# A transformer layer pair on one core: expert products joined to an open second half, and the gates, rounding and transposes of the middle moved

## What was changed

In the tail, the second half of a sequence is done one step later than before, in two pieces of six matmuls with the transpose of the weighted z between them, and its accumulation is left open: the expert product of the second 256 columns is added to it in PSUM. The expert product of the first 256 columns goes to the bank of the first half once that has been read. The first half of the next sequence runs ahead of all this. The last sequence is stored second half first. The hidden transpose of sequence 7 goes by DMA like the others. In the loop, the third convolution writes to a bank of the gate products and is issued after the third chunk of b = 3. The gates and scales of sequences 2 to 7 are computed on GpSimd, except the reciprocal. Of the down weights, parts 2 and 4 are rounded on ScalarE, not on VectorE, and the absolute sum of part 3 is taken on VectorE, not on ScalarE. The transposes of x for sequence 2 are issued before the selected rows. Cut to its core (declarations of semaphores and some banks are left out):

```diff
--- before.py
+++ after.py
@@ -36,7 +36,6 @@
 KH = H // P
 KF = -(-F // P)
 FL = F - (KF - 1) * P
-HT_EARLY = 8
 M_KEPT = 2
 CHUNKS = [(0, 464), (464, 464), (928, 448)]
 NC = len(CHUNKS)
...
@@ -72,8 +71,8 @@
 Y_ORDER = (0, 1, 2, 4, 3, 5, 6, 7)
 HALF_H = H // 2
 HALF_Z = HALF_H + ZL
-DOWN_BY_ACT = (1, 3)
-SUMMED_BY_ACT = 4
+DOWN_BY_ACT = (1, 2, 3, 4)
+SUMMED_BY_ACT = 3
 def build(nc, x, head, w_gate_t, w_up_t, w_down_t, cond_w, w_base_t, b_base,
...
@@ -98,7 +95,7 @@
         bank_delta = [bank[2], bank[3], bank[6], bank[7]]
         bank_cb = [bank[4], bank[5], bank[4], bank[5]]
         bank_sel = bank[3]
-        bank_conv = [bank[6][:, 512 - NB:512], bank[4][:, 512 - NB:512], bank[2][:, 0:NB]]
+        bank_conv = [bank[6][:, 512 - NB:512], bank[4][:, 512 - NB:512], bank[4][:, 512 - NB:512]]
         bank_total = [bank[7][:, 0:KH], bank[7][:, 0:KH], bank[2][:, 0:len(DOWN_PARTS)]]
         bank_warm = bank[4]
...
@@ -415,12 +413,11 @@
             def transpose_h(b):
                 sp.wait_ge(hint_done, b + 1)
                 if b >= 1:
-                    sp.wait_ge(ht_done, ht_copies(b - 1))
+                    sp.wait_ge(ht_done, b - 1 + 1)
                 sp.dma_start(ht_i, h_i[:, b % 2, :], transpose=True).then_inc(ht_landed, 16)
             for b in range(NB):
-                if b < H_BY_DMA:
-                    transpose_h(b)
+                transpose_h(b)
                 if X_BY_DMA <= b + 3 < NB:
                     transpose_x(b + 3)
@@ -429,11 +426,12 @@
             for i, b in enumerate(Y_ORDER[:-1]):
                 sp.wait_ge(res_done, i + 1)
+                sp.wait_ge(y_added[1], i + 1)
                 sp.dma_start(out[b], xs[:, b, :]).then_inc(stored, 16)
             last = Y_ORDER[-1]
-            for half in range(2):
+            for half in (1, 0):
                 h = slice(half * HALF_H, (half + 1) * HALF_H)
-                sp.wait_ge(res_done, NB + half)
+                sp.wait_ge(*((res_done, NB) if half == 0 else (y_added[1], NB)))
                 sp.dma_start(out[last, :, h], xs[:, last, h]).then_inc(stored, 16)
             sp.wait_ge(stored, 16 * (NB + 1))
@@ -453,8 +451,30 @@
             pool.tensor_scalar(two_row[:], part[:], float(3 * ZC), 1.0, ALU.is_lt, ALU.add).then_inc(rows_done, 1)
+            steps = [0]
+            def chained(ins):
+                steps[0] += 1
+                ins.then_inc(pool_chain, 1)
+                pool.wait_ge(pool_chain, steps[0])
+            def x_scales(g):
+                o = slice(*GROUPS[g])
+                pool.wait_ge(ycond_done, g + 1)
+                chained(pool.tensor_scalar(gate[:, o], ytanh[:, o], 0.5, 0.5, ALU.mult, ALU.add))
+                pool.wait_ge(rmax_done, RMAX_STEPS[g])
+                chained(pool.tensor_tensor(arow[:, o], rmax[:, o], gate[:, o], ALU.mult))
+                pool.tensor_scalar(arow[:, o], arow[:, o], EPS, None, ALU.max).then_inc(arow_done, 1)
+                pool.wait_ge(arow_done, g)
+                pool.wait_ge(w127_done, 2)
+                pool.tensor_scalar(s_g[:, o], arow[:, o], w127[:, 0:1], None, ALU.mult)
+                pool.tensor_scalar(s_u[:, o], arow[:, o], w127[:, 1:2], None, ALU.mult)
+                pool.wait_ge(rec_done, g)
+                pool.tensor_scalar(qx[:, o], qx[:, o], QMAX, None, ALU.mult).then_inc(qx_done, 1)
+                pool.wait_ge(qx_done, g)
             def x_quantise(b):
-                pool.wait_ge(qx_done, 2 if b < GROUPS[2][0] else 3)
                 if b - 2 < X_BY_DMA:
                     pool.wait_ge(xt_ps, b - 1)
                 else:
@@ -466,12 +486,15 @@
                 pool.wait_ge(hscale_done, b + 1)
                 pool.tensor_scalar(s_d[:, b:b + 1], harow[:, b:b + 1], w127[:, 2:3], None, ALU.mult).then_inc(sd_done, 1)
+            x_scales(1)
             x_quantise(2)
             x_quantise(3)
             x_quantise(4)
-            pool.wait_ge(winv_done, 3)
+            pool.wait_ge(w127_done, 3)
             for b in range(NB):
                 residual_scale(b)
+                if b == 1:
+                    x_scales(2)
                 if 5 <= b + 4 < NB:
                     x_quantise(b + 4)
@@ -625,23 +648,10 @@
                                scale=hq[:, b:b + 1]).then_inc(hint_done, 1)
             def hidden_evacuate(b):
-                if b < H_BY_DMA:
-                    act.wait_ge(ht_landed, 16 * (b + 1))
-                    if b >= 2:
-                        act.wait_ge(down_ps, b - 1)
-                    act.activation(h_t[:, b % 2, :, :], ht_i, ACT.Copy).then_inc(ht_done, 1)
-                    return
-                for half, (j0, j1) in enumerate(((0, HT_EARLY), (HT_EARLY, KF - 1))):
-                    act.wait_ge(ht_ps, 2 * (b - H_BY_DMA) + half + 1)
-                    if half == 0:
-                        act.wait_ge(down_ps, b - 1)
-                    src = bank_hTi[half]
-                    if half == 1:
-                        act.activation(h_t[0:FL, b % 2, KF - 1, :], src[0:FL, (j1 - j0) * P:(j1 - j0 + 1) * P],
-                                       ACT.Copy).then_inc(ht_done, 1)
-                    act.activation(h_t[:, b % 2, j0:j1, :],
-                                   src[:, 0:(j1 - j0) * P].rearrange("p (j e) -> p j e", e=P),
-                                   ACT.Copy).then_inc(ht_done, 1)
+                act.wait_ge(ht_landed, 16 * (b + 1))
+                if b >= 2:
+                    act.wait_ge(down_ps, b - 1)
+                act.activation(h_t[:, b % 2, :, :], ht_i, ACT.Copy).then_inc(ht_done, 1)
             def x1_high(b):
                 act.wait_ge(x1t_ps, b + 1)
@@ -664,22 +674,22 @@
                     for k in range(M_KEPT, KH):
                         m_copy(k)
                 if b == 1:
+                    x_evacuate(2)
                     weight_sum_down(1)
                 if b == 3:
-                    conv_out(2)
                     act.wait_ge(ms_ps, 1)
                     act.activation(ms_h, bank_ms.rearrange("p (k c) -> p k c", k=KH),
                                    ACT.Copy).then_inc(msh_done, 1)
                 if b == 1:
                     silu_chunk(1, 2)
-                if 1 <= b < NB - 1:
+                if 2 <= b < NB - 1:
                     x_evacuate(b + 1)
                 if b == 1:
                     weight_sum_down(2)
-                    weight_sum_down(3)
                 if b == 0:
                     x_evacuate(1)
                 if b == 2:
+                    rounded_down(2)
                     rounded_down(3)
                 if b != 1:
                     silu_chunk(b, 2)
@@ -688,6 +698,7 @@
                     silu_chunk(1, 0)
                     weight_sum_down(0)
                 if b == 3:
+                    conv_out(2)
                     x1_high(0)
                 if b in (5, 6):
                     m_high(2 * (b - 5))
@@ -697,6 +708,8 @@
                     act.wait_ge(rows_done, 5)
                     act.activation(b_full[0:3 * ZC, :], b_full[0:3 * ZC, :], ACT.Copy,
                                    scale=two_row[0:3 * ZC, :]).then_inc(b_full_done, 1)
+                if b == 2:
+                    rounded_down(4)
                 if b >= 1:
                     hidden_evacuate(b - 1)
                 hidden_round(b)
@@ -718,23 +731,16 @@
             x1_high(5)
             exponentials(0)
             hidden_evacuate(7)
+            exponentials(1)
             zt_out(0)
-            exponentials(1)
             x1_high(6)
+            exponentials(2)
             zt_out(1)
-            exponentials(2)
             x1_high(7)
-            zt_out(2)
-            exponentials(4)
-            zt_out(4)
-            exponentials(3)
-            zt_out(3)
-            exponentials(5)
-            zt_out(5)
-            exponentials(6)
-            exponentials(7)
-            zt_out(6)
-            zt_out(7)
+            for b, done in zip(Y_ORDER[3:], Y_ORDER[2:]):
+                exponentials(b)
+                zt_out(done)
+            zt_out(Y_ORDER[-1])
...
@@ -809,7 +815,7 @@
                     pe.wait_ge(ld_band, 16)
                     pe.wait_ge(delta_done, KH)
                 if g == 2:
-                    pe.wait_ge(x1_done, 1)
+                    pe.wait_ge(silu_done, chunk_no(3, 1) + 1)
                 b0, b1 = GROUPS[g]
                 pe.matmul(bank_conv[g][:, 0:b1 - b0], band[:], ymean[:, b0:b1], start=True,
@@ -866,6 +872,8 @@
                     pe.wait_ge(silu_done, n - 1)
                 if n == 4:
                     pe.wait_ge(ycond_done, 2)
+                if n == chunk_no(4, 0):
+                    pe.wait_ge(ycond_done, 3)
                 for k in range(KH):
                     mm = pe.matmul(bank_g[n % 2][:, 0:w], xq_t[:, b % 2, k, :], tern_g[:, k, f0:f0 + w],
@@ -877,27 +885,12 @@
                                    start=(k == 0), stop=(k == KH - 1))
                 mm.then_inc(gu_ps, 1)
-            def hidden_transposes(b):
```

(172 more changed lines are left out.)

## The program it belongs to

```python
x = x + ffn_bitlinear(x * sigmoid(conv(mean(x))), w_gate, w_up, w_down)
h = x @ w_eff.T                       # w_eff: codebook values and a low-rank delta
y = h @ W_base.T + b_base
z = einsum(h, A[active])              # 4 experts of rank 8
alpha = softmax(log(prior) + h @ router.T + router_b)
x = x + y + einsum(z * alpha, B[active])
```

## Baseline

| what | value |
|---|---|
| time, median of 3 runs | 146.51 us (146.37 to 149.57) |
| the profiled execution: its own time, its span | 147.29 us, 145.5 us |
| PE busy (TensorE matmuls) | 130.7 us, 90% |
| DVE busy (VectorE) | 119.4 us, 82% |
| ACT busy (ScalarE) | 98.1 us, 67% |
| POOL busy (GpSimd) | 10.1 us, 7% |
| chain that ended last | PE 46%, issue 28%, DVE 11%, DMA 5% |

### One profiled run, no edit

The page is one execution under the profiler, slowest core; times in us unless marked ns, Lnnn a source line. Parts: engine busy times, 40 slices in busy tenths (PEclk is TensorE's granted clock), DMA queues, the critical chain, the costliest instruction groups (busy, mean ns, idle before and its releaser), DMA issues.

```text
span 145.5 us, 2306 instructions
## 1 busy us (share of the span) xinstructions
PE 130.7 (90%) x695; PEld 83.2 (57%) x695; DVE 119.4 (82%) x326; ACT 98.1 (67%) x165; POOL 10.1 (7%) x27
## 2 busy tenths in 40 slices
PE   6879999999789769979399999999999999999960
PEld 2245656663354326627255454554586969999940
DVE  2799899998999986999799939999997666866860
ACT  3799999997897999955267489897675513111210
POOL 6000000000000053000005200000000000000000
PEclk9999999999999977999999999999999999999999
DMA  5999999829900070711500907050500010111123
GB/s 159 334 395 419 421 421 404 319 26 373 381 20 0 0 135 5 137 30 28 99 0 7 147 21 135 0 99 2 104 0 2 0 72 5 72 72 72 72 106 114
DMA packets 20152, 18.96 MB, mean 130 GB/s; under 512 B 14150, under 2 KB 14534, under 8 KB 20140
## 3 DMA queue, kind: packets, MB, share of 16 engines
q1 hardware_dynamic: 20140, 18.82, 40.8%
HBM read 13.54 MB, written 2.10 MB: 107 GB/s over the span
## 4 chain that ended last, share of the span: by engine, by line
PE 46%; issue 28%; DVE 11%; DMA 5%; POOL 4%; ACT 2%; DVEq 0%; SPq 0%; POOLq 0%; ACTq 0%
PE bank L942 17%; PE bank L906 8%; PE bank L870 4%; PE bank L876 4%; PE bank L788 3%; PE bank L789 3%; DMA raw_gate<-raw_gate 3%; POOL head_sb L462 2%; DMA cond<-in_cond_w 2%; PE bank L799 2%; DVE masks L1110 2%; PE bank L917 2%; DVE cond L1098 1%; POOL s_d L467 1%; PE bank L747 1%
## 5 line engine op out<-in xcount | busy, mean ns | idle before, releaser
L942 PE MATMUL bank<-m_h,fr 128*128 128x292 f32 (+1 forms) x128 | 26.9, 298 | 0.0
L870 PE MATMUL bank<-tern_g,head_sb 128*128 128x464 bf16 (+1 forms) x96 | 23.4, 367 | 1.6 <-DVE tern_u L1172 0.8
L876 PE MATMUL bank<-tern_u,head_sb 128*128 128x464 bf16 (+1 forms) x96 | 23.3, 367 | 0.0
L906 PE MATMUL bank<-tern_d,delta 128*128 128x512 bf16 (+1 forms) x88 | 20.5, 379 | 1.0 <-DVE tern_d L1172 1.0
L942 PEld LDWEIGHTS bank<-m_h,fr 128*128 128x128 f32 x128 | 21.1, 189 | 0.3
L942 PE MATMUL bank<-m_l,fr 128*128 128x292 f32 (+1 forms) x64 | 18.5, 289 | 0.0
L1282 DVE TENSOR_TENSOR raw_gate<-bank,wbt 128x464 f32<-128x464 f32 (+1 forms) x24 | 15.1, 631 | 3.3 <-ACT wbt L617 3.0
L617 ACT ACTIVATE wbt<-bank,s_g 128x464 f32<-128x464 f32 (+1 forms) x24 | 14.9, 634 | 2.8 <-PE bank L870 2.7
L876 PEld LDWEIGHTS bank<-tern_u,head_sb 128*128 128x128 bf16 x96 | 9.6, 100 | 9.7 <-issue 0.9
L870 PEld LDWEIGHTS bank<-tern_g,head_sb 128*128 128x128 bf16 x96 | 9.2, 104 | 10.2 <-ACT head_sb L564 1.5
L624 ACT ACTIVATE raw_gate<-raw_gate,hq 128x1376 int16<-128x1376 f32 x8 | 11.5, 1438 | 4.9 <-DVE hq L1295 4.9
(11 more groups left out here) (149 smaller groups left out, 220.3 us busy)
## 6 DMA issues: line engine op xcount, KB each, us to landing
raw_gate<-in_w_gate_t SPq DMA_DIRECT2D x4, 688.0 KB, 8.3
raw_up<-in_w_up_t SPq DMA_DIRECT2D x4, 688.0 KB, 13.4
xs<-in_x SPq DMA_DIRECT2D x8, 256.0 KB, 13.2
out_x<-xs SPq DMA_DIRECT2D x7, 256.0 KB, 2.0
raw_down<-in_w_down_t SPq DMA_DIRECT2D x2, 768.0 KB, 5.3
cond<-in_cond_w SPq DMA_DIRECT2D x4, 256.0 KB, 4.4
wbt<-in_w_base_t SPq DMA_DIRECT2D x4, 256.0 KB, 10.2
raw_down<-in_w_down_t SPq DMA_DIRECT2D x2, 512.0 KB, 7.5
```

The source lines that it names most:

```text
L870: mm = pe.matmul(bank_g[n % 2][:, 0:w], xq_t[:, b % 2, k, :], tern_g[:, k, f0:f0 + w], start=(k == 0), stop=(k == KH - 1))
L876: mm = pe.matmul(bank_u[n % 2][:, 0:w], xq_t[:, b % 2, k, :], tern_u[:, k, f0:f0 + w], start=(k == 0), stop=(k == KH - 1))
L906: mm = pe.matmul(bank_down[:], h_t[0:rows, b % 2, j, :], tern_d[0:rows, j, :], start=(j == 0), stop=(j == KF - 1))
L942: mm = pe.matmul(dst, a[:, b, k, :], m[:, k, half, 0:w], start=(n == 0), stop=(n == 3 * KH - 1))
```

## Timing with the edit

Faster: a run takes 3.1% less time than it did.

The changed kernel takes 142.19 us (median of 4 runs, 141.76 to 142.5), the kernel before 146.97 us in the same rounds. The ratio is 0.9686, with a 95% interval of 0.9627 to 0.9744: about 4.6 us, or 3.1%, faster. The ratio leaves out slow runs, here one of the kernel before at 149.57 us that its median of 146.97 us includes. The profiled execution itself took 141.76 us, with a span of 140.0 us.

The account below looks back on a forecast made before the run. TensorE was taken as bound by its own work from about 73 us, VectorE setting the pace before; 2.0 us (convolution) plus 1 us (VectorE), with no net tail gain, made 3.0 us less: 143.6 us, range 142.0 to 145.5.

Parts of the forecast that it names:

- 3.0 us in the middle: Ahead of about 73 us: 2.0 us from the third convolution's gap plus 1 us net less on VectorE.
- nothing in the tail: Tail: 0.62 us of transposes and 0.7 us of waits for sums gained, set against a 1.3 us TensorE wait.
- The reading of the bottleneck: From about 73 us TensorE is never idle for long; before that, VectorE and the waits on it set the pace.
- The idle time before the third convolution: TensorE waits 2.33 us for sequence 0's residual; with the convolution behind the next chunk, 2.0 us counted as gained.
- The work taken off VectorE: Ahead of the first residual: part 2's rounding, two sets of gates and scales leave, one sum comes; 1 us less net.
- The forecast's way to a slower kernel: ScalarE's two added roundings delay the loop's hidden rows, only moving the gap; with the tail's stall, 147.0 us.
- The wait for the hidden rows in the tail: At the expert product: a 4.16 us transfer and its copy make TensorE wait 1.3 us.
- The end of the tail and the transposes: Waits for the sums of 0.44 and 0.25 us go, 0.7 us; eleven hidden transposes leave TensorE, 0.62 us.

Follow-up runs that it names:

- the middle alone: Kernel before, with convolution, gates and scales on GpSimd, roundings, sum and sequence 2's transposes of x as changed; tail and stores old: 142.48 us, ratio 0.9703.
- the tail alone: Changed kernel with convolution, gates, roundings, sums and transposes of x back in their old places; tail and last stores as changed: 146.49 us, ratio 0.9947.

## Review

### Why the prediction held, and where its steps missed

**The main cause.** The forecast was 143.6 us by 3.0 us in the middle and nothing in the tail; 142.19 us was measured, near the lower end of the range of 142.0 to 145.5 us. A gain of over 2%, which came, had been given a chance of 0.47, a little less than one within 2%. The main cause is the middle of the kernel: with the changes of the middle alone the kernel took 142.48 us, 0.9703 of the time before, and with those of the tail alone 146.49 us, 0.9947. Before, the tail's first matmul came at 106.09 us, with the middle changed at 103.07 (whole change) or 102.52 us (middle alone). Two things make it earlier: the first residual of the feed-forward layer starts 2.1 us earlier (70.71 to 68.57 us), because VectorE and ScalarE are done sooner ahead of it, and the third convolution no longer stands between that residual and TensorE's next work, which gives 0.6 to 1.5 us more.

**The reading of the bottleneck** was that TensorE is bound by nothing but its own work from 73 us on, and that the time is decided by how early this stretch begins. It held. From the first transposes of x1 to the tail's first matmul it took 32.8 us before, 32.5 us in the changed kernel and 32.9 us with the middle alone. With the middle changed and the tail old, the tail took the 35.4 us that it took before, only from an earlier start; and each of the three parts of the middle that was put back made the tail start later than in the changed kernel, by 1.2 to 2.7 us in the profiles.

**The idle time before the third convolution**, 2.33 us, of which 2.0 were counted. The mechanism was right, the size was most likely too large. With the convolution alone put back in its old place the kernel was 1.1 us slower (1.6 us by the medians), though TensorE again waited 2.08 us; this is uncertain by about 1 us, so the time alone does not rule out 2.0. From the residual to the first transposes of x1 it took 2.62 us before, 2.00 us in the changed kernel, whose clock was at half speed there, and 1.11 us with the middle alone, so 0.6 or 1.5 us were gained at that place. The forecast took TensorE's gap for the gain. With the gap gone TensorE comes to the transposes early and waits for VectorE: 0.66 us with the middle alone.

**The work taken off VectorE** was put at 1 us net. As work this was about right: ahead of the first residual VectorE gave up seven small steps for the gates and scales (1.29 us) and two roundings (0.75 and 0.47 us, of which the forecast named the first only), and took over the sum (1.22 us); of the small steps a reciprocal of 0.17 us stays, so it has 1.1 us less. But the residual came 2.1 us earlier. The step that was missed is ScalarE's queue. ScalarE was busy 9.91 of the 10 us from 50 to 60, and the forecast counted the sum, 1.06 us, as a load for VectorE only, not as what everything behind it in ScalarE's queue waits for. With the roundings and the sum put back, ScalarE's own first rounding of the down weights, for which VectorE waits, started 1.31 us later, the residual 1.50 us later, and the kernel was 1.2 us slower. The scale of the down weights was 1.07 us later too, but that alone costs nothing: between the kernel before and the kernel with the tail alone changed, which have the same middle, the scale differed by 0.97 us and the residual by the 0.2 us that were there ahead of it. With the gates and scales and the place of the transposes of x put back, ScalarE's rounding started 1.29 us later and the kernel was 1.5 us slower. In the kernel before it started 1.69 us later, not 2.6, so the two parts act on the same queue and their prices do not simply add.

So two sizes in the middle were off in opposite directions, the convolution too large and the work ahead of the residual too small, and that their sum of 3.0 us met the 3.0 us of the profiles is in part luck. In time the middle alone gave 4.4 us, with an interval of 3.1 to 5.6. The forecast's way to a slower kernel, that ScalarE's added roundings delay the hidden rows of the loop, did not come: in the profiles ScalarE copied the hidden rows at 53.10 us, where it had copied them at 54.80 us.

The Trainium skill, "Perfetto Trace Analysis", section "Optimizing Scalar/DVE Operations", says that with VectorE saturated it may pay to hand work to ScalarE or even GpSimd, and warns that GpSimd and VectorE share a port, so that a move between these two may bring nothing. The trace agrees with the first half. The second half did not show here: the steps moved write 1 to 3 elements for each partition, VectorE's products of up to 464 columns took 631 ns on average before and 630 ns after, and the one that ran beside the last of these steps, at 47.69 us, took 0.61 us.

**The wait for the hidden rows in the tail** was put at 1.3 us and cancelled the gain of the tail. This is the term of the tail that was mis-sized. The forecast took a transfer of 4.16 us, as one in the loop had; the one in the changed kernel took 3.49 us. It also left 0.9 us between the end of the copy and the end of the copy of z, which took 0.5 us (110.57 to 111.11). ScalarE was at the copy of z at 110.85 us, and TensorE came to the expert product at about the same moment and waited less than 0.3 us. That the mechanism is real is shown where the gates were put back: the transfer took 4.8 us and TensorE waited 1.29 us. With the roundings put back it was 4.1 us and 0.57 us. TensorE and ScalarE reach this point almost together, so a few tenths of the transfer decide, and a single duration from the loop was too thin a ground for a full 1.3 us in the sum.

**The end of the tail and the transposes** were put at 0.7 and 0.62 us. From the last matmul of layer two to the end of the last sum it was 1.87 us and is 0.91 us (136.77 to 137.68), so 0.96 us, of which 0.24 us are the expert product of the sequence before, which moved ahead of that matmul. Net the tail's stretch is 0.8 us shorter, with the tail alone (35.40 to 34.53) and with everything (34.61). TensorE's busy time in that stretch fell by 0.5 us and its idle time by 0.3 us. The tail alone also gave 0.8 us in time, with an interval of 0.2 to 1.4.

**What remains.** The profiles of the kernel before and of the changed kernel also differ by 1.7 us from the last sum to the end (4.0 and 2.3 us). With the old stores and the middle changed it is 2.4 us, near the 2.3 of the changed kernel, so the 4.0 us before are most likely chance of that one execution, which no run here proves. Holding back the store of the last sequence but one changed the time by 0.6 us, which is no more than the uncertainty.

### What to carry to other kernels

When an engine idles in front of a step, do not take the gap for the gain: ask what it would wait for next. A gap of 2.08 us of TensorE cost 1.1 to 1.6 us here, and without it TensorE waited 0.66 us for VectorE instead. Where work is balanced between engines, look for the queue that is full and ask what stands behind the piece that you move: here a sum of 1.3 us taken out of ScalarE's full queue brought all behind it forward by 1.3 us, while the weight scale, which looked like the value that everything waits for, could come 0.97 us later at no cost. And a wait that a new transfer may cause in a full stretch should be priced with the spread of the transfer's durations, not with one of them.

### What the runs showed of the hardware

**The clock fell in most executions, and in the profiles it mattered where it fell.** The granted clock fell from 1.0 to 0.5 (2.4 to 1.2 GHz) for some 3 us or more, in the profiled executions not at the same place. The busy times in windows, of before, the tail alone, the changed kernel, and the one with the roundings put back (stretch, its us, then busy us and instructions of PE, PEld, DVE, ACT, POOL, then the clock granted, DMA share, GB/s):

```profile
50.00:52.00 2.00, 0.40 (x5) 0.23 (x4) 1.87 (x6) 2.00 (x4) 1.26 (x2) 1.00 0.58 111
...
54.00:56.00 2.00, 2.00 (x8) 1.11 (x7) 1.05 (x4) 2.00 (x3) 0.00 (x0) 0.50 0.06 12
```

```profile
70.00:72.00 2.00, 0.60 (x5) 0.45 (x6) 1.21 (x2) 0.21 (x2) 0.00 (x0) 1.00 0.65 124
72.00:74.00 2.00, 2.00 (x8) 1.01 (x7) 1.75 (x4) 1.20 (x3) 0.00 (x0) 0.61 0.00 0
```

```profile
62.00:64.00 2.00, 1.09 (x7) 0.45 (x5) 1.86 (x7) 1.83 (x3) 0.00 (x0) 1.00 0.16 32
...
66.00:68.00 2.00, 2.00 (x7) 0.76 (x5) 1.97 (x5) 0.78 (x3) 0.00 (x0) 0.50 0.30 47
```

```profile
54.00:56.00 2.00, 1.02 (x7) 0.65 (x8) 1.61 (x9) 2.00 (x4) 0.00 (x0) 1.00 0.00 0
...
58.00:60.00 2.00, 2.00 (x10) 1.33 (x10) 1.74 (x4) 2.00 (x3) 0.00 (x0) 0.50 0.94 174
```

In each of them TensorE had been idle shortly before: busy 0.40 of 2 us in the kernel before, 0.60, 1.09 and 1.02 of 2 us in the others. The Trainium skill, "TensorE: Matmul & The Clock Gate", Part 1, has the clock set by how busy the engine has been of late, at half or full rate; by that rule, the traces agree, with 0.50 and 1.00. Not every idle stretch was followed by a fall, though. Before and with the tail alone the middle is the same work with the same two gaps, at 50 to 52 and at 69 to 71 us; in one profile the clock fell after the first, in the other after the second. With the gates put back TensorE was again busy 0.40 of 2 us from 50 to 52, and the clock stayed at 1.00.

What a fall costs depends on what else is waited for. After the first gap it lay under waits for VectorE and ScalarE: the convolution started at 71.61 us, against 71.40 us without it, and 0.2 us were there already ahead of the fall. The tail began at 106.09 us. After the second gap the fall lay where TensorE has no slack, and the tail began at 107.28 us, 1.2 us later for the same work. The middle alone had its clock at 1.00 from 50 to 70 us and started its tail at 102.52 us; the changed kernel, with a fall at 66 to 70 us and the same middle, at 103.07 us. So marks of a single profile can be off by some 0.5 to 1.2 us by this alone, and this bears on the marks of the table too. In the times of whole executions a single fall did not show: the changed kernel took 142.02 us in its one run with a mean clock of 1.00 and 141.76 to 142.50 us in the three with 0.988, and the gates put back took 143.76 and 144.33 us at 1.00 and 143.84 and 143.88 us at 0.985 and 0.987.

**One and the same transfer took 3.5 to 4.8 us.** From the end of the rounding of sequence 7 to the start of ScalarE's copy, which waits for the transfer alone, it was 3.5 us in the changed kernel, 3.8 us with the tail alone, 4.1 us with the convolution and with the roundings put back, and 4.8 us with the gates put back. In the loop, the chain that ended last has a transfer of 5.05 us in the changed kernel and one of 4.16 us in the kernel before. What makes the difference was not tried.
